# Causal mask on the probabilities by GpSimd instead of on the scores by TensorE, with one more step between scores and values, in a transformer block on 8 cores

### What does this kernel compute?

```python
x = x + attn_a(layernorm(x), w_attn, w_proj, adapter, gating)   # 32 heads of 32, T = 1024, causal
x = x + ffn(layernorm(x), ...)
x = x + attn_b(layernorm(x), ...)
x = x + ffn(layernorm(x), ...)

# in attn_a
scores = einsum('bhqd,bhkd->bhqk', rope(q), rope(k)) / sqrt(hd)
scores = where(tril, scores, -inf)
y = einsum('bhqk,bhkd->bhqd', softmax(scores), v)
# plus attention to a prefix of 10 adapter rows, gated
```

### Which lines change?

The mask product and its two constants go. GpSimd sets the masked probabilities to zero instead, high and low part in one operation on the diagonal block, after VectorE's low part. The ring of probabilities has five places for four, the lag is three steps for two, and the lead of the maxima is 17 steps for 18. The projections of queries and keys take 18 steps for 21 and that of the values 16 for 10, dealt out by the columns of each step. GpSimd's other work is spread over the steps, the request of the first weights moves from step 16 to 9, and the other places follow.

```diff
-        self.lead = self.n + 6
+        self.lead = self.n + 5
         self.banks = 3
-        self.ring = 4
-        self.lag = 2
+        self.ring = 5
+        self.lag = 3
...
-            if diag:
-                mm = pe.matmul(bank[:, 0:P], ident16[:], mask_main[:], start=False, stop=True, skip_group_check=True)
-            mm.then_inc(SA.st_ready, 1)
+            pe.matmul(bank[:, 0:q1 - q0], kst[:, j % 4, kt * P:(kt + 1) * P], qst[:, j % 4, q0:q1],
+                      start=True, stop=True).then_inc(SA.st_ready, 1)
...
+        def pool_mask(pool, g, k):
+
+            kt, q0, q1 = HA.main[k % HA.n]
+            u = HA.slots * g + k
+            if q0 != kt * P:
+                return
+            pool.wait_ge(SA.lo_done, u + 1)
+            diagonal = prob[:, :, u % HA.ring, 0:P]
+            pool.affine_select(out=diagonal, in_=raw(diagonal), compare_op=ALU.is_ge, fill=0.0, base=0,
+                               pattern=[[0, 2], [1, P]], channel_multiplier=-1).then_inc(SA.masked, 1)
...
-            pe.wait_ge(SA.lo_done, u + 1)
+            if q0 == kt * P:
+                pe.wait_ge(SA.masked, MASKS * g + masks_before(k + 1))
+            else:
+                pe.wait_ge(SA.lo_done, u + 1)
...
-        PROJECT_AT = {Q0: range(41, 48), Q1: range(0, 7), K0: range(7, 14), K1: range(14, 21), V0: range(25, 30), V1: range(30, 35)}
-        KEYS_VALUES_AT, TURN_KEYS_AT = range(21, 25), 26
-        SCORES_AT, TURN_V_AT = (36, 37), (38, 39)
-        COPY_OUT_AT = {0: Q0, 7: Q1, 14: K0, 21: K1, 30: V0, 35: V1}
-        ADAPTER_EVICT, ADAPTER_OUT_AT = 25, (37, 38)
-        ROPE_DVE_AT, ROPE_HI_AT = (1, 8, 15, 22), (4, 11, 18, 25)
-        ADAPTER_KEYS_DVE, VALUES_AT = 27, (39, 40)
-        RECIPROCALS = 6
+        PROJECT_AT = {Q0: range(42, 48), Q1: range(0, 6), K0: range(6, 12), K1: range(12, 18), V0: range(21, 29), V1: range(29, 37)}
+        KEYS_VALUES_AT, TURN_KEYS_AT = range(18, 21), 23
+        SCORES_AT, TURN_V_AT = (31, 38), (40, 41)
+        COPY_OUT_AT = {0: Q0, 6: Q1, 12: K0, 18: K1, 29: V0, 37: V1}
+        ADAPTER_EVICT, ADAPTER_OUT_AT = 21, (32, 39)
+        ROPE_DVE_AT, ROPE_HI_AT = (1, 7, 13, 19), (7, 11, 17, 23)
+        ADAPTER_KEYS_DVE, VALUES_AT = 24, (41, 42)
+        RECIPROCALS = 7
         ADAPTER_EARLY = (37, 38)
-        WEIGHTS, STACKS = (16, 30, 36), (27, 29, 39, 1)
-        DENOMINATORS, STORE, ADAPTER_STORE = 4, 14, 41
+        ROPE_POOL_AT = ((2, 3, 9), (8, 10, 13), (14, 15, 19), (20, 21, 25))
+        ADAPTER_ZERO, RESULT_ADD, RESULT = 6, 11, 16
+        WEIGHTS_POOL_AT = ((26, 27, 28), (31, 32, 33), (42, 43, 44))
+        WEIGHTS, STACKS = (9, 24, 36), (26, 28, 40, 3)
+        DENOMINATORS, STORE, ADAPTER_STORE = 7, 19, 41
...
+        def shares(slots):
+
+            count = dict.fromkeys(slots, 0)
+            for _ in range(PROJECTION):
+                k = min(slots, key=lambda k: step_columns(k) + HALF * count[k])
+                count[k] += 1
+            return count
...
-            pool_a_rope(pool, g + 1, 0)
-            if not first:
-                a_result_add(pool, g - 1)
-            pool_a_rope(pool, g + 1, 1)
-            if not first:
-                a_result(pool, g - 1)
-            for i in (2, 3):
-                pool_a_rope(pool, g + 1, i)
-            for p in range(3):
-                if more >= 2:
-                    pool_a_weights(pool, g + 2, p)
+            for k in range(HA.slots):
+                pool_mask(pool, g, k)
+                for i, at in enumerate(ROPE_POOL_AT):
+                    if k in at:
+                        pool_a_rope(pool, g + 1, i, at.index(k))
+                if k == RESULT_ADD and not first:
+                    a_result_add(pool, g - 1)
+                if k == RESULT and not first:
+                    a_result(pool, g - 1)
+                for p, at in enumerate(WEIGHTS_POOL_AT):
+                    if k in at and more >= 2:
+                        pool_a_weights(pool, g + 2, p, (at.index(k),))
...
-                if (k + 5) % HA.n == 0 and ((k + 5) // HA.n < 4 or more):
-                    sp_max_rows(sp, g, (k + 5) // HA.n, last=not more)
+                if (k + 4) % HA.n == 0 and ((k + 4) // HA.n < 4 or more):
+                    sp_max_rows(sp, g, (k + 4) // HA.n, last=not more)
```

More of the change, by code:

```diff
@@ L138, in build_program @@
         ident = keep("ident", [P, P], F32)
-        ident16 = keep("ident16", [P, P], BF16)
-        mask_main = keep("mask_main", [P, P], BF16)
         at_raw = keep("at_raw", [P, CC, AK], F32)
@@ L195, in build_program @@
         att = Region(keep.at)
-        phl = att.split("prob", [P, HA.ring, HALF])
+        prob = att("prob", [P, 2, HA.ring, HALF], F32R)
+        phl = [prob[:, s] for s in range(2)]
         y = att("y", [P, T], F32)
@@ L317, in __init__ @@
                 self.y_rows = [sem(f"{n}y_rows{i}") for i in range(2)]
-                self.aux = sem(f"{n}aux")
+                self.aux, self.masked = sem(f"{n}aux"), sem(f"{n}masked")
                 self.w_in = [sem(f"{n}w_in{i}") for i in range(3)]
@@ L322, in __init__ @@
                 self.src_hi, self.src_lo = sem(f"{n}src_hi"), sem(f"{n}src_lo")
-                self.v_hi, self.v_lo, self.fill = sem(f"{n}v_hi"), sem(f"{n}v_lo"), sem(f"{n}fill")
+                self.v_hi, self.v_lo = sem(f"{n}v_hi"), sem(f"{n}v_lo")
                 self.aug_in = [sem(f"{n}aug_in{i}") for i in range(2)]
@@ L491, in pool_start @@
             pool.memset(ident[:], 0.0).then_inc(c_set, 1)
-            pool.memset(mask_main[:], 0.0).then_inc(c_set, 1)
             pool.memset(mask_max[:], 0.0).then_inc(c_set, 1)
             pool.memset(raw(ak_cur[:]), 0.0).then_inc(c_set, 1)
-            pool.wait_ge(c_set, 4)
+            pool.wait_ge(c_set, 3)
             row_minus_column = dict(base=0, pattern=[[-1, P]], channel_multiplier=1)
@@ L498, in pool_start @@
                                **row_minus_column).then_inc(c_set, 1)
-            pool.affine_select(out=mask_main[:], in_=mask_main[:], compare_op=ALU.is_ge, fill=MASKED,
-                               base=0, pattern=[[1, P]], channel_multiplier=-1).then_inc(c_set, 1)
             pool.affine_select(out=mask_max[:, HALF - P:HALF], in_=mask_max[:, HALF - P:HALF], compare_op=ALU.is_ge, fill=MASKED,
                                **row_minus_column).then_inc(c_set, 1)
[L503 to L506, removed]
+            pool.wait_ge(c_set, 5)
+            pool.memset(raw(kst[96:98, :, :]), 1.0).then_inc(c_set, 1)
+            pool.wait_ge(c_set, 6)
+            pool.memset(raw(vst[:, :, :, 2 * HD:VROW]), 1.0).then_inc(c_set, 1)
             for part in range(3):
@@ L519, in dve_start @@
         def dve_start(dve):
-            dve.wait_ge(c_set, 7)
-            dve.tensor_copy(ident16[:], ident[:])
+            dve.wait_ge(c_set, 5)
             for t in range(TT + 2):
@@ L530, in pe_start @@
         def pe_start(pe):
-            pe.wait_ge(c_set, 7)
+            pe.wait_ge(c_set, 5)
             early_products = [mm for part in range(2) for mm in pe_project(wq[part], halves=(0,), out=FIRST_BANKS[part])]
@@ L650, in pe_scores @@
             kt, q0, q1 = HA.main[c]
-            diag = q0 == kt * P
             bank = main_bank(u)
-            mm = pe.matmul(bank[:, 0:q1 - q0], kst[:, j % 4, kt * P:(kt + 1) * P], qst[:, j % 4, q0:q1],
-                           start=True, stop=True)
-            if diag:
-                mm = pe.matmul(bank[:, 0:P], ident16[:], mask_main[:], start=False, stop=True, skip_group_check=True)
-            mm.then_inc(SA.st_ready, 1)
+            pe.matmul(bank[:, 0:q1 - q0], kst[:, j % 4, kt * P:(kt + 1) * P], qst[:, j % 4, q0:q1],
+                      start=True, stop=True).then_inc(SA.st_ready, 1)
         def act_exp(act, g, k):
@@ L682, in dve_lo, with masks_before @@
                               raw(phl[0][:, u % HA.ring, 0:q1 - q0]), ALU.subtract).then_inc(SA.lo_done, 1)
+        def masks_before(k):
+            return sum(HA.main[i % HA.n][0] * P == HA.main[i % HA.n][1] for i in range(k))
+        MASKS = masks_before(HA.slots)
+        def pool_mask(pool, g, k):
[7 more added lines that the diff above has]
+                               pattern=[[0, 2], [1, P]], channel_multiplier=-1).then_inc(SA.masked, 1)
         def value_slot(g, j):
@@ L748, in pe_project, with step_columns @@
                                c == CC - 1 and (a, x) == PRODUCTS[-1])
-        PROJECT_AT = {Q0: range(41, 48), Q1: range(0, 7), K0: range(7, 14), K1: range(14, 21), V0: range(25, 30), V1: range(30, 35)}
-        KEYS_VALUES_AT, TURN_KEYS_AT = range(21, 25), 26
-        SCORES_AT, TURN_V_AT = (36, 37), (38, 39)
-        COPY_OUT_AT = {0: Q0, 7: Q1, 14: K0, 21: K1, 30: V0, 35: V1}
-        ADAPTER_EVICT, ADAPTER_OUT_AT = 25, (37, 38)
-        ROPE_DVE_AT, ROPE_HI_AT = (1, 8, 15, 22), (4, 11, 18, 25)
-        ADAPTER_KEYS_DVE, VALUES_AT = 27, (39, 40)
-        RECIPROCALS = 6
-        ADAPTER_EARLY = (37, 38)
-        WEIGHTS, STACKS = (16, 30, 36), (27, 29, 39, 1)
```

(96 more changed lines are left out.)

### What did one profiled run look like?

How to read it: one execution, slowest core, us unless ns; L and a number is a source line. 1 busy time by engine, 2 the same in 40 slices (tenths; PEclk the granted TensorE clock), 3 DMA queues, 4 the chain that set the end, 5 groups by cost and what they waited for, 6 DMA issues and landing times.

```text
span 1130.7 us, 15637 instructions; the slowest of 8 cores (1120.9 to 1130.7 us)
## 1 busy us (share of the span) xinstructions
PE 1032.1 (91%) x5304; PEld 786.4 (70%) x5304; DVE 750.8 (66%) x1826; ACT 568.6 (50%) x1175; POOL 309.5 (27%) x189
## 2 busy tenths in 40 slices
PE   2967999999999999999999987889997999998858
PEld 2755777777767777777777754558885888876647
DVE  7735757867867777777777689862574325827752
ACT  4503657767666766666677585761212010217610
POOL 2113332543533524425325102050041000014310
PEclk9989899999999999999999998899998999997969
DMA  7042134243253252343432351627202003125101
GB/s 243 1 103 73 29 88 98 72 106 80 67 124 76 67 128 58 95 105 80 105 75 75 67 128 52 198 69 266 75 1 74 1 4 127 74 54 110 57 1 37
DMA packets 39469, 94.47 MB, mean 84 GB/s; under 512 B 13502, under 2 KB 14558, under 8 KB 39390
## 3 DMA queue, kind: packets, MB, share of 16 engines
q1 hardware_dynamic: 39102, 92.43, 30.3%
q0 software_dynamic: 288, 1.05, 0.2%
HBM read 47.09 MB, written 10.44 MB: 51 GB/s over the span
## 4 chain that ended last, share of the span: by engine, by line
PE 68%; DVE 12%; SPq 6%; ACT 5%; DMA 4%; issue 4%; POOL 1%; ACTq 0%; DVEq 0%; POOLq 0%
PE banks L802 16%; PE banks L1823 14%; PE banks L702 8%; PE banks L587 5%; PE banks L653 4%; SPq L639 3%; PE banks L455 2%; DMA kst<-srck_lo 2%; PE banks L829 2%; PE banks L2057 2%; PE banks L2162 2%; PE banks L1813 2%; ACT prob_hi L674 2%; DVE prob_lo L681 1%; PE banks L2131 1%
## 5 line engine op out<-in xcount | busy, mean ns | idle before, releaser
L665 ACT ACTIVATE banks<-banks 128x512 f32<-128x512 f32 (+3 forms) x384 | 184.7, 481 | 145.4 <-PE banks L656 77.0
L681 DVE TENSOR_TENSOR prob_lo<-banks,prob_hi 128x512 fp32r<-128x512 f32 (+3 forms) x384 | 211.1, 550 | 16.2 <-ACT prob_hi L674 15.6
L674 ACT CAST prob_hi<-banks 128x512 fp32r<-128x512 f32 (+3 forms) x384 | 185.1, 482 | 8.3
L614 DVE CUSTOM_DVE_ANT_0 banks<-banks,mask_max 128x384 f32<-128x384 f32 (+3 forms) x256 | 126.1, 493 | 77.4 <-PE banks L587 76.5
L587 PE MATMUL banks<-kst,qst 96*128 96x512 f32 (+3 forms) x384 | 154.3, 402 | 14.0 <-DMA kst<-srck_lo 9.2
L653 PE MATMUL banks<-qst,kst 98*128 98x512 f32 (+3 forms) x384 | 139.8, 364 | 10.6 <-DVE prob_lo L681 8.4
L802 PE MATMUL banks<-xt_hi,wq_hi 128*128 128x512 f32 x336 | 135.9, 405 | 9.0 <-POOL wq_lo L1029 7.7
L702 PE MATMUL banks<-prob_hi,vst 128*66 128x512 f32 (+3 forms) x384 | 134.4, 350 | 5.2 <-ACT y_out L717 4.4
L617 DVE TENSOR_REDUCE m_part<-banks 128x1 f32<-128x512 f32 x128 | 88.2, 689 | 73.8 <-PE banks L587 73.7
L802 PE MATMUL banks<-xt_lo,wq_hi 128*128 128x512 f32 x336 | 134.6, 401 | 0.0
L802 PE MATMUL banks<-xt_hi,wq_lo 128*128 128x512 f32 x336 | 134.6, 400 | 0.0
(11 more groups left out here) (279 smaller groups left out, 1956.9 us busy)
## 6 DMA issues: line engine op xcount, KB each, us to landing
wq_raw<-w_qkv_dram SPq DMA_DIRECT2D x24, 512.0 KB, 3.9
X<-x_in_dram SPq DMA_DIRECT2D x8, 1024.0 KB, 9.3
qst<-srcq_hi SPq DMA_DIRECT2D x64, 128.0 KB, 2.4
kst<-srck_hi SPq DMA_DIRECT2D x64, 128.0 KB, 2.4
w_raw<-w_base_dram SPq DMA_DIRECT2D x12, 512.0 KB, 5.9
qst<-srcq_lo SPq DMA_DIRECT2D x32, 128.0 KB, 2.4
kst<-srck_lo SPq DMA_DIRECT2D x32, 128.0 KB, 2.4
y<-y_out SPq DMA_DIRECT2D x64, 64.0 KB, 2.0
```

Source lines behind the costliest of these rows:

```text
L614: dve.tensor_tensor_reduce(out=scores, in0=scores, in1=mask_max[:, HALF - (k1 - k0):HALF], scale=1.0, scalar=LOWEST, op0=ALU.add, op1=ALU. ...
L665: act.activation(scores, scores, ACT.Exp, scale=SCALE_A).then_inc(SA.exp_done, 1)
L674: act.copy(phl[0][:, u % HA.ring, 0:q1 - q0], main_bank(u)[:, 0:q1 - q0]).then_inc(SA.hi_done, 1)
L681: dve.tensor_tensor(phl[1][:, u % HA.ring, 0:q1 - q0], main_bank(u)[:, 0:q1 - q0], raw(phl[0][:, u % HA.ring, 0:q1 - q0]), ALU.subtract).t ...
```

### What were the times without the change?

| what | measured |
|---|---|
| median of 3 runs | 1133.32 us |
| the profiled execution: its own time | 1132.52 us |
| its span on the slowest core (core 4) | 1130.7 us |
| TensorE busy, whole span | 91% |
| VectorE / ScalarE / GpSimd busy | 66% / 50% / 27% |
| TensorE busy in 200:300, 300:400, 400:500, 500:600 us | 98.8%, 97.4%, 97.6%, 98.5% at granted clock 1.00 |
| mask products (line 656) | 256, first at 98.1, last at 747.4 us |
| GpSimd, largest operation in a group (128x1024, lines 1029, 1065, 1071) | 2.39 to 2.41 us |
| GpSimd, rope (128x512, lines 1006, 1009, 1011) | 1.78, 1.29, 1.29 us |
| GpSimd, a mask select on 128x128 float32 (line 497) | 0.29 us |

### Faster or slower?

The kernel now needs 1.5% more time.

The changed kernel takes 1150.12 us (median of 4 runs, 1146.8 to 1152.27) against 1132.78 us before (1131.52 to 1134.55). The ratio is 1.0149, 95% interval 1.0121 to 1.0178: slower by 1.5%, about 17 us. The forecast was 1116 us.

What follows compares the result with a forecast made beforehand. The prediction took TensorE to bound the attention stage. Its terms, -22 mask products, -7 stacks, +7 longer lag, +4 Pool's masks and +1 longer drain, summed to -17 us, so 1116 us, range 1102 to 1130.

Steps and rivals of the forecast that it cites:

- TensorE bounds the stage, and only what leaves or stalls it counts: Attention stage: TensorE is 97 to 99% busy at full granted clock in the middle groups of heads, about 81 us each.
- The mask products, 22 us: TensorE in attention: removing 256 mask products saves an estimated 0.085 us each, 22 us together; 14 us by columns.
- Stacks requested earlier, 7 us back: Stacks requested five steps ahead of use instead of three: 7 of the 9.2 us TensorE waited for them are regained.
- The longer lag delays the denominators and the maxima behind them, 7 us: Group starts: denominators come one step later, next head's maxima wait behind them in SyncE's queue; 1 us in seven groups.
- Pool's masks mostly fit into the extra step of lag, 4 us: Pool's mask, about 0.5 us, mostly fits the extra lag step; 4 us added for times it does not.
- The way to slower: Late Pool masks stall TensorE 0.8 us in 32 heads, maxima cost 2 us per group: about 1144 us; slower: 0.08.

### Why was the prediction wrong?

The forecast was 1116 us and faster; measured were 1150.12 us, 1.49% more than before. In short: taking out the mask products shortened the kernel by less than forecast, Pool's masks cost far more, and one request of SyncE got in front of another.

**Main cause.** The mask went from TensorE, where it cost 14.2 us of the attention part (the old kernel without mask products), to Pool, where it cost 29.4 us: with the last group's loads of y_sum put behind the row maxima, the changed kernel's ratio to the kernel before was 1.002 with Pool's masks and 0.975 without them. On top of that the last group lost 13.6 us, because the y_sum loads (3.67 MB) came ahead of the row maxima of a head. With these loads issued one step later, the changed kernel is level with the one before, ratio 1.002 (0.998 to 1.0061). The gains in that kernel, 14.2 us of products, 6.4 us of an earlier start and 7.7 us left over, are about what Pool's masks cost.

**TensorE bounds the stage, and only what leaves or stalls it counts.** Right: TensorE was 19 us less busy, and the kernel was slower by what stalled it. But the stalls came from Pool and SyncE by two and three steps in between, not from the new wait on the mask, and some of them appear as soon as work leaves TensorE.

**The mask products, 22 us.** The 0.085 us estimated for each was what it held TensorE for: in a middle group (1 to 6) of the old kernel without them, TensorE worked 2.71 us less for 32 products. But the term was taken whole as time saved, and it was 14.2 us of attention, 12 us of the whole by ratio. The rest came back as waits, most of it for the row maxima. That 14 us by columns alone comes near is luck.

**Stacks requested earlier, 7 us back.** Wrong. The request moved in the program from step 27 to 26 and its use from step 30 to 31, but it waits for Pool's low part of the keys, and that stood behind a mask which waited 3.88 us for VectorE. The wait stayed: 9.2 us before, 7.7 after. With the low part one step earlier, or without Pool's masks, the step that reads the stacks took 2.03 us for 3.45, and its wait was gone: the earlier request does pay once Pool lets it out. (The low part is the rounding remainder of the keys, one of the operations of rope, the rotary embedding, that Pool does.)

**The longer lag delays the denominators and the maxima behind them, 7 us.** The wait is there, the cause not shown. The second head of a group waited 0.81 us for its maxima, 0.26 before, about 4 us over seven groups. But the old kernel without its mask products, with the old lag, waited 0.80 us there too, so shorter steps of TensorE alone make this wait.

**Pool's masks mostly fit into the extra step of lag, 4 us.** This is the step that failed: they cost 29.4 us. The operation was 0.41 us, close to my 0.5, and TensorE's direct wait for a mask was 4.5 us in group 0 and little else. I asked whether Pool delivers a mask in time, and never what Pool's other work now waits for. A queue runs in order, so each mask's wait for VectorE became a wait of all the rope work behind it. With the waits kept and the operation left out, 17.7 of the 29.4 us remained; with the masks kept and two of the rope operations moved ahead of a mask by one step, 15.5 us went. The other 11.7 us came with the operations themselves; a piece of it is that Pool's low part of the keys now ran at the same time as VectorE's multiply by the sine and stretched it from 0.69 to 1.58 us, ahead of the row maxima that TensorE needed. That collision, too, is in part a matter of the waits: with the waits alone the multiply still took 1.28 us.

**The way to slower.** I named late masks at the diagonal tiles and 2 us a group for the maxima, 1144 us. The time was near, 1150.12 us measured, but by luck: TensorE did not stall for masks in every head.

**What was left out.** The diff moved the request of the maxima from step 19 to step 20 of the last group, where the y_sum loads are issued: 13.6 us, and the largest single wait, 15.7 us. It could have been read from the program. Also left out was a gain: the change also put the first request of the next group's weights at the head of SyncE's queue, the wait of 7.4 us for the weights' low part went, and the first exponential came 7.3 us earlier in the changed kernel's trace, 6.4 us with the loads later. The values step at 41 and the next queries at 42, one step nearer to each other, go with a new wait of 0.7 us a group.

**Open.** How the 11.7 us that came with Pool's operations divide between the port, Pool's own lateness and the late first mask was not isolated; group 0 alone has 5.4 of them, give or take the 0.9 us by which group 0 varied between two executions. The 8 us left over are not traced to a single move: 652.3 less 14.2, plus 29.4, plus 11.4 (the loads, over all groups) would be 678.9, and 671.2 was measured. Most of it is at the ends: without any masks the new program beats the old one by 4.9 us in group 0 and 1.9 us in group 7, and by 0.1 us in each of the middle groups (78.0 for 78.1), where its new waits use up what the stacks gained.

### What carries over to other kernels?

Before work is put on an engine with time to spare, list what stands behind it in that engine's program and who needs that: the new operation's wait is inherited by all of it, and that Pool was 27% busy said nothing on it. Put work that others wait for ahead of an operation with a late input; two places moved by one step gave back 15.5 us here. Count what leaves the bounding engine as an upper bound: of 0.085 us freed a product, 0.055 us reached the time, the rest became waits for whatever came last next. When requests are moved between steps, look at every step of every stage, the last group too, where a large load may now share the step with a small transfer that TensorE waits for.

### What did the runs show of the hardware?

A VectorE multiply with two SBUF inputs (128x512 float32) took 1.58 us for 0.69 when a Pool operation of 1.28 us had started 0.26 us before it. When VectorE was first, it was Pool's that stretched: line 1036 took 1.80 us, begun 0.05 us after VectorE's multiply, and about 1.28 us alone:

```profile
263.34 1.80 POOL L1036 TENSOR_TENSOR turn<-turn,cos 128x512 f32<-128x512 f32 x1 [0.28 <-DVE rot L975]
```

The second of two rows of 4 KB took 10.57 us to land behind 3.67 MB issued from the same queue, 8.95 us in the old kernel with that order, and 1.8 us otherwise. A mask product of 128 columns in bfloat16 behind a float32 one held TensorE for 0.085 us, with the 0.053 us of its columns in it. Over 700:750, with the standstill of 15.7 us in it, the granted clock was 0.69; with the loads one step later it was 0.79 and before the change 0.90.
